# Attention pass 2 of a macaron layer: the next chunk's q projection interleaved with this chunk's output projection

### What does this kernel compute?

```python
def proj(w, bias):
    return (hidden_states @ w.T + bias).reshape(b, s, H, DH)   # H=16, DH=128
q = proj(wq, bq)
k = proj(wk, bk)
v = proj(wv, bv)
q = jnp.einsum('bshd,md->bshm', q, wmap_q)                     # m: 64
k = jnp.einsum('bshd,md->bshm', k, wmap_k)
q = jax.nn.elu(q) + 1.0
k = jax.nn.elu(k) + 1.0
kv = jnp.einsum('bshm,bshd->bhmd', k, v)
ksum = k.sum(axis=1)
norm = jnp.einsum('bshm,bhm->bsh', q, ksum) + EPS
out = jnp.einsum('bshm,bhmd->bshd', q, kv) / norm[..., None]
out = out.reshape(b, s, HID)
return out @ wo.T + bo

x = x + 0.5 * _L0_ffn_ref(_layernorm(x), ...)
x = x + _L0_attn_ref(_layernorm(x), ...)
x = x + 0.5 * _L0_ffn_ref(_layernorm(x), ...)
```

### What does the change do?

In pass 1 the transposes that write the statistics' columns, and the two copies behind them, are emitted after the first K run of a chunk, and the chunk's first V run gets a wait on `sv`. In pass 2 the chunk's row work, load, q blocks and norm become functions; chunk 0's are emitted ahead of the loop, those of chunk ci + 1 within the output loop of chunk ci. They use `ps_kv` in place of `ps_a` and `ps_b`, and `qe`, `abc` and `cbc` are doubled.

```diff
                 b.do("vector", lambda e: e.tensor_scalar(
...
                 b.wait("tensor", "sv")
-                b.wait("tensor", "ss")
-                for tb in range(nb):
-                    b.do("tensor", lambda e, tb=tb: e.transpose(
-                        ps_b[:, 512 + 2 * tb:512 + 2 * tb + 1],
-                        rows_is[0:1, tb * 128:(tb + 1) * 128],
-                        idf[0:1, 0:1]), None)
-                    b.do("tensor", lambda e, tb=tb: e.transpose(
-                        ps_b[:, 512 + 2 * tb + 1:512 + 2 * tb + 2],
-                        rtmp[0:1, CH + tb * 128:CH + (tb + 1) * 128],
-                        idf[0:1, 0:1]), "st" if tb == nb - 1 else None)
-                b.wait("vector", "st")
-                b.do("vector", lambda e, J0=J0: e.tensor_copy(
-                    mst[:, 2 * J0:2 * (J0 + nb)], ps_b[:, 512:512 + 2 * nb]))
-                b.wait("scalar", "sv")
-                b.do("scalar", lambda e, J0=J0: e.copy(
-                    mstb[:, 2 * J0:2 * (J0 + nb)], mst[:, 2 * J0:2 * (J0 + nb)]))
+                def emit_mst_tm(J0=J0):
+                    b.wait("tensor", "ss")
+                    for tb in range(nb):
+                        b.do("tensor", lambda e, tb=tb: e.transpose(
+                            ps_b[:, 512 + 2 * tb:512 + 2 * tb + 1],
+                            rows_is[0:1, tb * 128:(tb + 1) * 128],
+                            idf[0:1, 0:1]), None)
+                        b.do("tensor", lambda e, tb=tb: e.transpose(
+                            ps_b[:, 512 + 2 * tb + 1:512 + 2 * tb + 2],
+                            rtmp[0:1, CH + tb * 128:CH + (tb + 1) * 128],
+                            idf[0:1, 0:1]), "st" if tb == nb - 1 else None)
+                    b.wait("vector", "st")
+                    b.do("vector", lambda e, J0=J0: e.tensor_copy(
+                        mst[:, 2 * J0:2 * (J0 + nb)], ps_b[:, 512:512 + 2 * nb]))
+                    b.wait("scalar", "sv")
+                    b.do("scalar", lambda e, J0=J0: e.copy(
+                        mstb[:, 2 * J0:2 * (J0 + nb)],
+                        mst[:, 2 * J0:2 * (J0 + nb)]))
                 b.wait("sync", "ss")
...
@@ -877,6 +879,8 @@
                                 wke[:, d * HM + a0: d * HM + a1],
                                 start=(d == 0), stop=(d == KD - 1)),
                                 "st" if last else None)
+                    if tb == 0:
+                        emit_mst_tm()
                     b.wait("vector", "st")
                     b.wait_m("vector", g_kt[par])
                     b.do("vector", lambda e, a_col=a_col: e.scalar_tensor_tensor(
@@ -899,6 +903,8 @@
                     for half in (0, 1):
                         reg = ps_b if half == 0 else ps_a
                         b.wait_m("tensor", g_rb if half == 0 else g_ra)
+                        if tb == 0 and half == 0:
+                            b.wait("tensor", "sv")
...
@@ -1098,89 +1104,106 @@
             g_reg = [None, None, b.mark("sv"), b.mark("sv")]
             g_qt = [None, None]
             g_x2b = [None, None]
...
+            g_at = [None]
             g_ninv = None
             g_tm = [None, None]
             g_xb = [None, None]
...
+            g_qps = [None, None]
+            NCH2 = T // CH
+
+            def emit_ac_rows(c):
+                par = c & 1
+                J0 = (c * CH) // 128
+                po = par * CH
+                b.wait_m("tensor", g_qps[0])
+                b.wait_m("tensor", g_qps[1])
                 b.wait("tensor", "sv")
                 for tb in range(nb2):
                     b.do("tensor", lambda e, tb=tb, J0=J0: e.transpose(
...
+                        ps_kv[0:1, tb * 128:(tb + 1) * 128],
                         mst[:, 2 * (J0 + tb):2 * (J0 + tb) + 1],
                         idf[:, :]), None)
                     b.do("tensor", lambda e, tb=tb, J0=J0: e.transpose(
...
+                        ps_kv[0:1, 512 + tb * 128:512 + (tb + 1) * 128],
                         mst[:, 2 * (J0 + tb) + 1:2 * (J0 + tb) + 2],
                         idf[:, :]), "st" if tb == nb2 - 1 else None)
                 b.wait("vector", "st")
...
                 b.do("vector", lambda e: e.tensor_copy(
...
+                    rtmp[0:1, 0:CH], ps_kv[0:1, 0:CH]))
+                b.do("vector", lambda e: e.tensor_copy(
+                    rtmp[0:1, CH:2 * CH], ps_kv[0:1, 512:512 + CH]))
                 b.wait("tensor", "sv")
...
+                bcast_row(rtmp[0:1, 0:CH], CH, ps_kv[:, 0:CH], last_sem=False)
+                bcast_row(rtmp[0:1, CH:2 * CH], CH, ps_kv[:, 512:512 + CH],
+                          last_sem=True)
                 b.wait("vector", "st")
...
+                b.do("vector", lambda e, po=po: e.tensor_copy(
+                    abc[:, po:po + CH], ps_kv[:, 0:CH]))
+                b.do("vector", lambda e, po=po: e.tensor_copy(
+                    cbc[:, po:po + CH], ps_kv[:, 512:512 + CH]))
+                g_qps[0] = b.mark("sv")
+                g_qps[1] = b.mark("sv")
+
+            def emit_xh_load(c):
+                b.wait_m("sync", g_at[0])
+                b.do("sync", lambda e, c0=c * CH: e.dma_start(
                     out=xh[:].rearrange("p (k t) -> p k t", k=KD),
...
+                    in_=xlns.rearrange("(k p) t -> p k t", p=128)
+                        [:, :, c0:c0 + CH]), "sxl", 16)
+
+            def emit_q_block(c, j):
+                par = c & 1
+                qoff = par * KHM * CH
+                po = par * CH
+                half = j & 1
+                reg = ps_kv[:, half * 512:half * 512 + CH]
+                b.wait_m("tensor", g_qps[half])
                 b.wait("tensor", "sxl")
...
+                for d in range(KD):
+                    b.do("tensor", lambda e, j=j, d=d, reg=reg: e.matmul(
+                        reg[:, 0:CH],
+                        wqe[:, d * HM + j * 128: d * HM + (j + 1) * 128],
+                        xh[:, d * CH:(d + 1) * CH],
+                        start=(d == 0), stop=(d == KD - 1)),
+                        "st" if d == KD - 1 else None)
+                if j == KHM - 1:
+                    g_at[0] = b.mark("st")
+                b.wait("vector", "st")
+                b.wait_m("vector", g_qt[half])
+                jp = half * CH
+                b.do("vector", lambda e, reg=reg, jp=jp, po=po: e.tensor_tensor(
+                    qtmp[:, jp:jp + CH], reg[:, 0:CH], abc[:, po:po + CH],
+                    ALU.mult))
+                b.do("vector", lambda e, j=j, jp=jp, po=po: e.scalar_tensor_tensor(
+                    qtmp[:, jp:jp + CH], cbc[:, po:po + CH], csq[:, j:j + 1],
+                    qtmp[:, jp:jp + CH], ALU.mult, ALU.add))
+                g_qps[half] = b.mark("sv")
+                b.wait_m("vector", g_tm[half])
+                b.do("vector", lambda e, j=j, jp=jp: e.tensor_scalar(
+                    tmpf[:, jp:jp + CH], qtmp[:, jp:jp + CH],
+                    bq_c[:, j:j + 1], 0.0, ALU.add, ALU.min))
+                b.wait("scalar", "sv")
+                b.do("scalar", lambda e, jp=jp: e.activation(
+                    out=tmpf[:, jp:jp + CH], in_=tmpf[:, jp:jp + CH], func=AF.Exp))
+                b.wait("vector", "ss")
+                b.do("vector", lambda e, j=j, jp=jp: e.tensor_scalar(
+                    qtmp[:, jp:jp + CH], qtmp[:, jp:jp + CH],
+                    bq_c[:, j:j + 1], 0.0, ALU.add, ALU.max))
+                b.do("vector", lambda e, j=j, jp=jp, qoff=qoff: e.tensor_add(
+                    qe[:, qoff + j * CH:qoff + (j + 1) * CH],
+                    tmpf[:, jp:jp + CH], qtmp[:, jp:jp + CH]))
+                g_qt[half] = b.mark("sv")
+                g_tm[half] = b.mark("sv")
+
+            def emit_norm(c, qed):
+                nonlocal g_ninv
+                qoff = (c & 1) * KHM * CH
+                b.wait_m("tensor", qed)
                 b.wait_m("tensor", g_ninv)
                 for j in range(KHM):
...
+                    b.do("tensor", lambda e, j=j, qoff=qoff: e.matmul(
                         ps_kv[0:H, 0:CH], strukt[:, j * H:(j + 1) * H],
...
+                        qe[:, qoff + j * CH:qoff + (j + 1) * CH],
                         start=(j == 0), stop=(j == KHM - 1),
                         skip_group_check=True),
                         "st" if j == KHM - 1 else None)
@@ -1189,6 +1212,18 @@
                     ninv[:, 0:CH], ps_kv[0:H, 0:CH], ATT_EPS, None, ALU.add))
                 b.do("vector", lambda e: e.reciprocal(ninv[:, 0:CH], ninv[:, 0:CH]))
                 g_ninv = b.mark("sv")
+
+            emit_ac_rows(0)
+            emit_xh_load(0)
+            for j in range(KHM):
+                emit_q_block(0, j)
+            qe_done = b.mark("sv")
+            emit_norm(0, qe_done)
+
+            for ci in range(NCH2):
+                c0 = ci * CH
+                par = ci & 1
+                qoff = par * KHM * CH
                 b.wait_m("tensor", g_ninv)
```

(105 more changed lines are left out.)

### Where does the old version spend its time?

One profiled execution on the slowest core, in us unless ns is written; L12 is line 12 of the kernel. 1 busy time (PEld: TensorE's weight loads), 2 busy tenths in 40 slices (PEclk: granted clock), 3 DMA queues, 4 the chain that ended last, 5 costly groups with the idle time before them and its releaser, 6 DMA issues.

```text
span 6732.2 us, 61394 instructions; the slowest of 8 cores (6701.5 to 6732.2 us)
## 1 busy us (share of the span) xinstructions
PE 5219.9 (78%) x23504; PEld 2277.4 (34%) x23504; DVE 2257.7 (34%) x2032; ACT 1017.3 (15%) x1012; POOL 695.7 (10%) x649
## 2 busy tenths in 40 slices
PE   2678999948999993277746664678999848999993
PEld 0223444313444431123322221223444313444431
DVE  3433333343333323222223443433333343333323
ACT  2031111101111110111100002031111101111110
POOL 0001111101111110100000000001111101111110
PEclk7788999978999997588867776788999978999997
DMA  4465888775888876611143224465888885888875
GB/s 77 73 93 56 76 76 78 98 171 67 78 76 76 77 79 153 128 47 44 35 85 72 85 63 121 73 94 54 78 76 76 98 175 67 76 77 77 76 79 156
DMA packets 1327121, 574.79 MB, mean 85 GB/s; under 512 B 1228378, under 2 KB 1244890, under 8 KB 1326834
## 3 DMA queue, kind: packets, MB, share of 16 engines
q0 software_dynamic: 1202528, 335.63, 51.5%
q1 hardware_dynamic: 96658, 168.12, 8.7%
q10 hardware_dynamic: 27648, 67.12, 2.7%
HBM read 830.88 MB, written 75.50 MB: 135 GB/s over the span
## 4 chain that ended last, share of the span: by engine, by line
PE 71%; DMA 12%; DVE 11%; ACT 3%; issue 2%; SPq 1%; DVEq 0%; ACTq 0%; POOL 0%; POOLq 0%
PE ps_a L507 26%; PE ps_b L507 26%; PE ps_a L609 3%; PE ps_b L609 3%; DMA p_xb<-x1s 2%; DMA x2s<-p_x2b 2%; PE ps_a L874 2%; PE ps_a L906 2%; DMA f_ysq<-ysc 2%; DMA g_xbS<-x2s 1%; DMA g_ysq<-ysc 1%; PE ps_b L906 1%; DMA f_xbS<-x 1%; PE ps_b L553 1%; PE ps_kv L553 1%
## 5 line engine op out<-in xcount | busy, mean ns | idle before, releaser
L507 PE MATMUL ps_a<-g_xln,g_wst 128*128 128x512 bf16 x4096 | 916.1, 382 | 0.0
L507 PE MATMUL ps_a<-f_xln,f_wst 128*128 128x512 bf16 x4096 | 916.0, 382 | 0.0
L507 PE MATMUL ps_b<-f_xln,f_wst 128*128 128x512 bf16 x4096 | 904.9, 379 | 0.0
L507 PE MATMUL ps_b<-g_xln,g_wst 128*128 128x512 bf16 x4096 | 904.9, 379 | 0.0
L534 DVE TENSOR_TENSOR g_tmpf<-g_sil,g_wbc 128x1024 f32<-128x1024 f32 x224 | 274.5, 1225 | 1001.0 <-ACT g_sil L517 1000.8
L534 DVE TENSOR_TENSOR f_tmpf<-f_sil,f_wbc 128x1024 f32<-128x1024 f32 x224 | 274.5, 1225 | 1000.1 <-ACT f_sil L517 999.9
L507 PEld LDWEIGHTS ps_a<-g_xln,g_wst 128*128 128x128 bf16 x4096 | 403.3, 99 | 495.1 <-issue 19.4
L507 PEld LDWEIGHTS ps_a<-f_xln,f_wst 128*128 128x128 bf16 x4096 | 403.2, 99 | 495.1 <-issue 19.1
L507 PEld LDWEIGHTS ps_b<-f_xln,f_wst 128*128 128x128 bf16 x4096 | 400.9, 98 | 483.2
L507 PEld LDWEIGHTS ps_b<-g_xln,g_wst 128*128 128x128 bf16 x4096 | 400.7, 98 | 483.3
L494 POOL DMA_DIRECT2D g_wst<-expert_w x256 | 292.3, 1142 | 2455.6 <-PE ps_a L507 1188.4
(11 more groups left out here) (325 smaller groups left out, 4034.6 us busy)
## 6 DMA issues: line engine op xcount, KB each, us to landing
f_wst<-expert_w POOLq DMA_DIRECT2D x256, 512.0 KB, 7.6
g_wst<-expert_w POOLq DMA_DIRECT2D x256, 512.0 KB, 6.8
f_xbS<-x SPq DMA_DIRECT2D x64, 512.0 KB, 4.3
p_xb<-x1s SPq DMA_DIRECT2D x128, 256.0 KB, 4.4
g_xbS<-x2s SPq DMA_DIRECT2D x64, 512.0 KB, 4.5
f_wst<-proj_w POOLq DMA_DIRECT2D x32, 512.0 KB, 8.2
f_xb<-x SPq DMA_DIRECT2D x32, 512.0 KB, 6.0
x1s<-f_x1b ACTq DMA_DIRECT2D x32, 512.0 KB, 6.2
```

The source lines that it names most:

```text
L507: wp=wp, reg=reg: e.matmul(reg[:, a0:a1], wst[:, wp * WKW + k * 128: wp * WKW + (k + 1) * 128], xln[:, k * CH + a0: k * CH + a1], start=(k ...
```

### How fast was the old version?

| | before |
|---|---|
| median of 2 runs | 6748.39 us |
| profiled execution, its own time | 6733.75 us |
| its span on the slowest core | 6732.2 us |
| spans of the 8 cores | 6701.5 to 6732.2 us |
| mean granted TensorE clock, 8 cores | 0.871 to 0.875 |
| PE busy | 5219.9 us, 78% |
| DVE busy | 2257.7 us, 34% |
| PE idle between 3584 and 4074 us, for VectorE (L1181, L1113, L1197, L1212, L1145, L151, ...) | largest entries 48.8, 30.6 and 18.2 us |
| stretch 3710 to 3836 us (one chunk of pass 2) | PE busy 83.79 us, DVE 49.14 us, granted clock 0.77 |

### Faster or slower?

Faster: a run takes 0.86% less time than it did.

| | before | after |
|---|---|---|
| timed runs compared | 6737.42 to 6758.0 us | 6682.79 to 6703.72 us |
| ratio after / before | | 0.9914, 95% interval 0.9894 to 0.9933 |
| profiled execution | 6733.75 us | 6673.25 us |
| its spans, 8 cores | 6701.5 to 6732.2 us | 6647.3 to 6671.7 us |

The change makes the kernel 0.9% faster, about 58 us (0.0086 x 6750). Many runs had one die at a lower clock and took 6880 us and more; the ranges and ratios leave such runs out.

What follows compares the result with a forecast made beforehand. The prediction took pass 2's separate q part, paced by VectorE, and its store-held output loop as the bound the change relieves. 6748 - 90 (pass 2) + 30 (pass 1) = 6688 us, range 6655 to 6725 us.

Steps and rivals of the forecast that it cites:

- the output loop is held by its stores, 52 us for 16 blocks: Pass 2 output loop: 5.25 us store plus 0.76 us vector operation, about 6.4 us per two blocks, PE mostly idle.
- the interleaving earns it and not the new buffers: Pass 2 with q work emitted behind the output loop: almost no gain left, loop 485 to 500 us, kernel 6735 to 6751.
- A merged step of 5.3 us: Pass 2, q block beside output block: vector chain plus 0.8 us, about 5.3 us in place of 3.2, eight times.
- 30 us per chunk, three times: Pass 2: 60 us of q part taken away, 30 us of added work, so 90 us saved over three chunks.
- The loss in pass 1: First V run waits for the K chain, about 6.5 us later in four chunks; with lower clock, 30 us lost.
- TensorE might stay at its low clock in the merged loop and leave 6780 us: Pass 2 merged loop: steps of 24 matmuls take 9.2 us instead of 5.3, 94 us eat the gain.

### Why was the prediction right?

The main cause, with its number: the chunk's q projection now runs inside the output projection of the chunk before, which used to stand still for its stores. This takes 91 us off pass 2's chunk loop (489.0 to 398.4 us at the median of the cores), and a wait that is wider than it has to be gives 35 us back in pass 1 (538.9 to 574.1 us). The forecast was 90 us gained, 30 us lost and 6688 us in all; the kernel took 6683 to 6704 us, ratio 0.9914. VectorE's waits for the stores in pass 2 (us in all, times, longest; core 5 before, then after) show what the interleaving covers and what it leaves:

```profile
DVE p_x2b L1227 <- DMA x2s<-p_x2b: 116.5, 48, 6.0
```
```profile
DVE p_x2b L1265 <- DMA x2s<-p_x2b: 55.0, 24, 4.0
```

**How much of the close hit is luck.** The terms of the sum were read from core 5, whose old loop was the longest of the eight (500.0 us). On that core the loop fell by 104.4 us, pass 1 grew by 31.8 us, and the span went from 6732.2 to 6660.0 us, 72 us less where 60 were forecast. The slowest core after the change is another one, and at the median the two stages sum to 55 us. The mechanism was right; that the total came within a few us is in part luck.

**That the output loop is held by its stores, 52 us for 16 blocks: right, and shown.** With four instead of two buffers for its transfers and nothing else changed, the old kernel's 16 blocks fell from 52 to 34.8 us and the loop of pass 2 from 489.0 to 428.6 us, while the transfers went at 210 in place of 156 GB/s. So they could go faster than they did; what was missing were buffers to work in during a store's 5.25 us. The Trainium skill ("DMA: Bandwidth & Descriptors", section "Rules for kernel authors") says to issue a transfer early, compute, and wait for it late. This trace agrees: a distance of two blocks with 1.73 us of matmuls each was too short, and one of two merged steps of 5.3 us is long enough. Saying that TensorE was "mostly idle" there was too strong. The windows view of the kernel before (us, busy time of PE, PEld, DVE, ACT and POOL with the number of instructions, granted clock, DMA share, GB/s) over that output loop has it busy 31.47 of 51.80 us, and at the 1.73 us per block that it takes at full clock the 16 blocks need 27.7 us.

```profile
3784.00:3835.80 51.80, 31.47 (x128) 12.38 (x126) 12.00 (x16) 0.00 (x0) 0.00 (x0) 0.86 0.56 156
```

**That the interleaving earns it and not the new buffers: right.** With every new function, PSUM place and doubled buffer kept, but the q work emitted behind the output loop, the loop took 484.0 us, and from the transposes to the select matmuls 59.1 us as against 60.0 before.

**A merged step of 5.3 us, the q block's chain on VectorE plus 0.8 us for the output block: right.** It measured 5.33 us under VectorE. But TensorE has only 3% to spare: with 24 matmuls at full clock a step is 5.18 us, and in chunk 1 it is TensorE that paces the first steps. VectorE and TensorE are so nearly level that, by these two lengths, a shorter vector chain alone would win at most 0.15 us per step.

**30 us per chunk, three times (60 us of q work taken away, 17 us of longer steps, 9 us of row work and 4 us of norm added): right in size.** 90.6 / 3 = 30.2 us at the median of the cores. Between the two chains that were read (core 5 before, core 2 after) it is more, 127.4 - 92.6 = 34.8 us, as it is on core 5 alone, 104.4 / 3. Most of these 4.8 us is one thing that the sum had left out: the select matmuls, which spread the inverse norm, now begin beside the last stores, so that 9.9 us are left between the last output block and the last multiplication by the inverse norm. Before, nothing ran beside them, and from their start to that multiplication it was 14.2 us (3768.68 to 3782.84), 4.3 us more. The last six output blocks of a chunk, behind the norm, still wait for their stores, and so does the whole output loop of the last chunk, beside which there is no q: of the 55.0 us left above, 30 us are in the last chunk.

**The loss in pass 1: right in its place, 5 us too small.** The new wait holds a chunk's first V run (32 matmuls) until the K chain on VectorE and ScalarE is done. The forecast was 6.5 us per chunk, 26 us, plus 4 us for a lower clock; the changed pass 1 with the old pass 2 had 571.5 us, +33 us, ratio 1.0054. The chain of waits of the changed kernel in the last chunk's first 128 tokens (core 5) shows the parts:

```profile
3347.18 1.24 DVE p_kt L898
...
3348.55 9.05 PE ps_b L912 x32
3357.61 6.92 PE ps_a L912 x32
```

and its windows, with the granted clock as third number from the end:

```profile
3348.50:3357.60 9.10, 9.05 (x33) 3.71 (x34) 0.00 (x0) 0.00 (x0) 0.00 (x0) 0.77 0.00 0
3357.60:3364.50 6.90, 6.90 (x33) 2.94 (x30) 1.28 (x1) 0.00 (x0) 0.00 (x0) 1.00 0.00 0
```

TensorE waits 8.0 us until the K chain has ended (3348.42), and after this pause the V run is granted 0.77 of the clock and takes 9.05 us instead of 6.9. K starts 1.7 us sooner after the statistics, since the transposes and two copies no longer stand ahead of it; the transposes take 0.6 us behind K instead. And the second V run no longer waits for the K chain itself, as it did before (core 5, all four chunks):

```profile
PE ps_a L906 <- DVE p_kt L894: 3.3, 4, 0.8
```

Per chunk this is 8.0 + 2.1 + 0.6 - 1.7 - 0.8 us, less 0.3 us of slightly shorter runs, 7.9 us, four times 31 to 32 us; core 5 lost 31.8 us (538.6 to 570.4). So the delay without the clock was smaller than forecast, 5.8 us and not 6.5 per chunk, and the term that was too small is the lower clock: 2.0 us in each of the four V runs (8.57 to 9.05 us), 8 us and not 4. What the other cores lost beyond core 5 lies mainly ahead of K, in the statistics: TensorE's 42 waits for `p_xq` went from 72.9 to 73.4 us on core 5 and from 74.7 to 81.8 us on core 3, which lost most (41.3 us). Why is not shown.

Narrowing the wait to the one copy that V has to wait for brought pass 1 to 534.6 us and the kernel to 6624.45 us in its profiled execution. The clock has two levels, 1.2 and 2.4 GHz, and 0.77 is a run that began at the lower and ended at the higher one. The chain of the kernel with this pass 1 and the old pass 2 (core 0) has the same V run in two pieces, 31 of its 32 matmuls (one record is missing):

```profile
3356.91 4.21 PE ps_b L912 x10
...
3361.16 4.70 PE ps_b L912 x21
```

These are 421 ns for each of the first ten; 4.70 us for the other 22 is 214 ns each. The Trainium skill ("TensorE: Matmul & The Clock Gate", section "Wait — 56ns, not 53.3ns?") gives 215.7 ns from start to start of back-to-back 512-column matmuls at 2.4 GHz. The run granted 1.00 agrees: 6.92 us / 32 = 216 ns.

**That TensorE might stay at its low clock in the merged loop and leave 6780 us: did not happen.** Over the whole chunk loop the granted clock of core 5 rose with the interleaving:

```profile
3581.60:4081.60 500.00, 340.13 (x1168) 135.00 (x1168) 195.77 (x279) 20.14 (x32) 0.00 (x0) 0.78 0.26 79
```
```profile
3606.70:4002.30 395.60, 324.85 (x1168) 130.83 (x1168) 195.75 (x280) 20.14 (x32) 0.00 (x0) 0.83 0.33 100
```

The first line is the kernel before, the second the changed one. TensorE's busy time for the same matmuls fell by 15 us. So of this core's 104 us the clock can have given about 15 at most; the rest is overlap.

### What carries over to other kernels?

A loop that stands still for transfers with two buffers is room for other work: look in the chain of waits for a store in every second step, and count what the matmuls alone would need. Try deeper buffers first. Here they gave 60 of the 91 us by a few lines (loop 428.6 us). Whether both together give more was not tried, but there is something left for the buffers: per core VectorE waited 93 to 118 us for the stores of pass 2 before, and still waits 48 to 58 us after the change. When an order is changed and a wait is added for safety, wait for the mark of the one operation that matters: `b.wait(engine, sem)` waits for everything emitted up to there, and where a long chain has just been emitted, that is the chain.

### What was not expected?

- The plain remedy was nearly as good: four buffers in the old kernel gave a profiled execution of 6662.14 us, below the changed kernel's 6673.25 us. It gains less in pass 2 but loses nothing in pass 1 (534.5 us).
- The spread of the old output loop over the cores, 475.4 to 500.0 us, is far wider than that of pass 1 in the same execution (538.6 to 539.4 us). The merged loop spreads over 395.6 to 407.2 us, with four buffers in the old kernel it is 421.7 to 432.0 us, and with the new pass 2 and the old pass 1 394.5 to 408.8 us. Both ways of covering the stores narrow it to 10 to 14 us, which points to the stores for most of the spread; why they differ from core to core was not tried. Pass 1 in its turn has spread since the change, to 570.4 to 580.7 us.
